# Row maxima of the attention scores: one bank at a time, or two banks in a pair

## The chip, the cores and the metric

The kernel runs on 8 cores of one Trainium2 chip, each with its own engines and its own share of the rows. TensorE multiplies, VectorE, ScalarE and GpSimd work elementwise, SyncE issues transfers. Each engine takes its instructions in order, and they wait for each other by semaphores. The metric is the device time in microseconds of the slowest core. The kernel before takes 455.24 us (median of 3 runs, 454.01 to 456.9).

## What is computed

A block of a transformer: gated cross-attention of 1024 query rows a batch to 2048 keys (4 batches, 512 channels, 16 heads of 32), then a gated sparse feed-forward part. Cut to the attention:

```python
q = _heads(x_q @ Wq.T + bq)
k = _heads(x_k @ Wk.T + bk)
v = _heads(x_v @ Wv.T + bv)
scores = jnp.einsum('bhqw,bhkw->bhqk', q, k) / np.sqrt(W)
scores = scores - 10000.0 * (1.0 - m)
p = jax.nn.softmax(scores, axis=-1)
h = jnp.einsum('bhqk,bhkw->bhqw', p, v)
x = x + jnp.tanh(g_xattn[0]) * h
```

The feed-forward part takes for each of 32 blocks the one of 64 columns whose gating score is largest; the change doesn't touch it.

## The kernel before

A core has 512 query rows (4 tiles of 128, ST = 4) of one batch and all 2048 keys (4 chunks of 512, CC = 4). The 16 heads make 4 groups of 4 (GROUPS, HG). Three stages follow each other: project (projections, and the maxima of the first group and most of the second), attend, ffn.

The softmax subtracts the maximum of each row ahead of the exponential. Attention itself works on transposed scores (keys on partitions, queries along a row), where a row maximum can't be taken along the row. So the scores are made twice: once as queries x keys only to take their maxima (matmul L962, reduction L895), and once as keys x queries for the exponential (matmul L979), into which the maxima go as one more row of the operand.

`LATER` lists the maxima that attend takes: 16 of group 1, and 64 each of groups 2 and 3, 144 in all, each a matmul of 128x512 into a PSUM bank and a reduction of it to one column. Three entries are "turn": the 16 maxima a query has in a group are brought into a row (reduction L899, transposition on TensorE L959, copy L891, transfer by SyncE). The turn of group g has to be done before attend starts on that group.

attend runs over 32 units, u = 0 to 31, 8 a group. A unit has two halves of 128 keys each, and a half four heads. What TensorE does in a unit, in order:

- 8 score matmuls (L979, q = 0 to 7) into a ring of 3 banks. Matmul n waits until exponential n - 3 (`exp_done`) is taken. ScalarE takes the exponentials in order (L866).
- the entries of `LATER` that fall to this unit (`items_of`: 146 entries over units 0 to 22, so 6 or 7 a unit), dealt out evenly behind the score matmuls. They use two banks in turn (`SLOT_RING` = 2); entry n waits for `slot_free` of entry n - 2.
- after q = 2 and q = 6 the products of the former unit's probabilities with V, four matmuls in four column groups (L989).
- after every second unit the column sums for the softmax's denominator (L995), for which GpSimd has added three of four heads (L818, L823, L828) and VectorE the fourth (L913).

VectorE reads the slots in the order of `LATER`, and puts the two additions of the former unit between them: the first after entry 2 (or half of the entries, if that is less), the second after entry 5 (`SHARE_AT`). Every eighth unit it copies its sum (L920). The last turn stands alone in unit 23. From unit 24 the slots are gone, and the score ring has a fourth bank.

Of the kernel before, what the change touches and what calls it, by code (L numbers as in the profile page):

```python
# [17 lines left out]
ALU = mybir.AluOpType  # L18
AX_X = mybir.AxisListType.X

P = 128
# [13 lines left out]
HG = P // W  # L35
GROUPS = H // HG
CC = SKV // N
JT = SKV // P
ST = N // P
# [4 lines left out]
HI0, HI1, LO, MASK_ROW, ONE_ROW, ROWS = 0, W, 2 * W, 3 * W, 3 * W + 1, 3 * W + 2  # L44
# [6 lines left out]
def item_column(h, s, c):  # L51

    return (h * ST + s) * CC + c


def chunk_items(g, c):
    return [("max", g, c, h, s) for h in range(HG) for s in range(ST)]

LEAD = 2


SETS = [(c, g, s) for c, g in ((0, 0), (0, 1), (1, 0), (1, 1), (2, 0), (3, 0), (2, 1)) for s in range(ST)]
TURN_AFTER = SETS.index((CC - 1, 0, ST - 1))

LATER = chunk_items(1, CC - 1)
for _g in range(2, GROUPS):
    _next = [item for c in range(CC) for item in chunk_items(_g, c)]
    LATER += _next[:LEAD] + [("turn", _g - 1)] + _next[LEAD:]  # L70
LATER += [("turn", GROUPS - 1)]

# [598 lines left out]
def attend(nc, ident, banks, x, bv, stacks, V, maxima, neg_max, shift, shift_loaded, w_spilled, spill_stored,  # L671
# [7 lines left out]
    K, Q = stacks  # L679
# [2 lines left out]
    QUADS = UNITS // 2  # L682
    QUADS_OF = PAIRS // 2
    SCORES = 2 * HG
    SCORE_RING, SLOT_RING, SUM_BANK, O_BANK, DEN_BANK = 3, 2, 5, 6, 7
    SLOT_BANK = SCORE_RING


# [4 lines left out]
    SPREAD = PAIRS * (GROUPS - 1) - 1  # L693
    EVEN = len(LATER) - 1
    items_of = [list(range(EVEN * u // SPREAD, EVEN * (u + 1) // SPREAD)) if u < SPREAD else [] for u in range(UNITS)]
    items_of[SPREAD] = [EVEN]

    SHARE_AT, VALUES_AT = (2, 5), 2

    TURN_AT = HG  # L700

# [11 lines left out]
    def pool_heads(g):  # L713

        return HG - 1 if g < GROUPS - 1 else HG // 2

    def sum_banks(g):
        return banks[:, SUM_BANK + 1 - (HG - pool_heads(g)):SUM_BANK + 1, :]

    with ExitStack() as ctx:  # L720
# [3 lines left out]
        def sem(name):  # L724
            return ctx.enter_context(nc.semaphore(name))
# [23 lines left out]
        slot_filled = sem("slot_filled")  # L749
        slot_free = sem("slot_free")  # L750
# [11 lines left out]
        def slot_of(entry):  # L762
            return LATER.index(entry)

        with nc.Block() as block:
# [118 lines left out]
            @block.vector  # L884
            def _(dve):
                def slot(n):
                    kind, g = LATER[n][:2]
                    bank = banks[:, SLOT_BANK + n % SLOT_RING, :]
                    dve.wait_ge(slot_filled, n + 1)
                    if kind == "turn":  # L890
                        dve.tensor_copy(shift[:, g, :], bank[0:HG * ST, 0:P]).then_inc(slot_free, 1)  # L891
                        return
                    _, _, c, h, s = LATER[n]
                    column = item_column(h, s, c)
                    dve.tensor_reduce(maxima[:, g, column:column + 1], bank, AX_X, ALU.max).then_inc(slot_free, 1)  # L895
                    if LATER[n] == chunk_items(g, CC - 1)[-1]:

                        dve.wait_ge(slot_free, n + 1)
                        dve.tensor_reduce(neg_max[:, 0:HG * ST], maxima[:, g, :].rearrange("p (r c) -> p r c", c=CC),  # L899
                                          AX_X, ALU.max, negate=True).then_inc(neg_max_ready, 1)  # L900

                def add(u, jj):

                    g, p = divmod(u, PAIRS)
                    total, terms = sum_banks(g), probs[:, u % 2, jj, pool_heads(g):HG, :]
                    dve.wait_ge(exp_done, SCORES * u + HG * (jj + 1))
                    if p == 0 and jj == 0:
                        if g > 0:
                            dve.wait_ge(sum_copied, g)
                        dve.tensor_copy(total, terms).then_inc(dve_summed, 1)  # L910
                        return
                    dve.wait_ge(dve_summed, 2 * u + jj)
                    dve.tensor_tensor(total, total, terms, ALU.add).then_inc(dve_summed, 1)  # L913

                def copy_sum(g):

                    dve.wait_ge(dve_summed, 2 * PAIRS * (g + 1) - (g == GROUPS - 1))
                    if g > 0:
                        dve.wait_ge(den_done, QUADS_OF * g)
                    dve.tensor_copy(quad_sum[:, g % 2, pool_heads(g):HG, :], sum_banks(g)).then_inc(sum_copied, 1)  # L920

                dve.memset(selector[:], 0.0).then_inc(zeros_ready, 1)
                dve.wait_ge(zeros_ready, 1)
                for g in range(GROUPS):
                    dve.memset(selector[:, g, g:g + 1], 1.0).then_inc(selector_ready, 1)
                for u in range(UNITS):
                    todo = items_of[u]
                    shares = [min(at, len(todo) // 2 if jj == 0 else len(todo)) for jj, at in enumerate(SHARE_AT)]
                    for at in range(len(todo) + 1):
                        for jj in range(2):  # L930
                            if u > 0 and shares[jj] == at:
                                add(u - 1, jj)
                        if at < len(todo):
                            slot(todo[at])
                    if u % PAIRS == 0 and u > 0:
                        copy_sum(u // PAIRS - 1)
                    if u == ZERO_AT:

                        dve.wait_ge(exp_done, SCORES * PAIRS * (GROUPS - 1))
                        dve.memset(m2_2[0:DL, :], 0.0).then_inc(m2_zeros, 1)  # L940
                        dve.wait_ge(mb_hi, 1)
                        dve.tensor_tensor(mb_h[:, 1, :], mb_f[:], mb_h[:, 0, :], ALU.subtract).then_inc(mb_lo, 1)
                    if u == HI_AT:
                        dve.wait_ge(m2_loaded, 16 * 2)
                        dve.tensor_copy(m2_2[DL:2 * DL, :], m2_f[DL:2 * DL, :]).then_inc(m2_hi, 1)
                add(UNITS - 1, 0)
                copy_sum(GROUPS - 1)

            @block.tensor
            def _(pe):  # L950
                def slot(n):
                    kind, g = LATER[n][:2]
                    bank = banks[:, SLOT_BANK + n % SLOT_RING, :]
                    if n >= SLOT_RING:
                        pe.wait_ge(slot_free, n - SLOT_RING + 1)
                    if kind == "turn":

                        pe.wait_ge(neg_max_ready, g)
                        pe.transpose(bank[:, 0:P], neg_max[:], ident[:]).then_inc(slot_filled, 1)  # L959
                        return  # L960
                    _, _, c, h, s = LATER[n]
                    pe.matmul(bank, Q[0:ONE_ROW, g, h, s * P:(s + 1) * P], K[0:ONE_ROW, h, c, g, :],  # L962
                              start=True, stop=True).then_inc(slot_filled, 1)

                def scores(u, q):

# [43 lines left out]
                for u in range(UNITS):  # L1010
                    todo = items_of[u]
                    for q in range(SCORES):
                        scores(u, q)
                        if u == SPREAD and q == TURN_AT:
                            slot(EVEN)
                        elif u < SPREAD:
                            for n in todo[len(todo) * q // SCORES:len(todo) * (q + 1) // SCORES]:
                                slot(n)
                        if q % HG == VALUES_AT and u > 0:
                            values(u - 1, q // HG)  # L1020

                    if u % 2 and u > 1:
                        denominators(u // 2 - 1)
# [379 lines left out]
def build(nc, x, ctxT, mask, g_attn, g_ffn, WqT, bq, WkT, bk, WvT, bv, m1, m2, mb, w1, w2, b2, out):  # L1403
    with ExitStack() as ctx:
        def sb(name, shape, dt):
# [29 lines left out]
        w1_l = sb("w1_l", [P, KT, DFF // N, N], F16)  # L1435
        w1_h, w2_h, w2_l = (K[:, :, :, g, :] for g in range(3))
        attend(nc, ident, banks, x, bv, (K, Q), V, maxima, neg_max, shift, shift_loaded, w_spilled, spill_stored,
               x_f, heads, den, gate, w1_h, w1_l, w2_h, w2_l, m1, m2, mb, m1_f, m1_h, m1_l, m2_f, m2_1, m2_2, m1_ready, m2_ready, bias_ready)
        ffn(nc, ident, banks, (K, Q), V, x_f, heads, den, gate, m1_h, m1_l, m2_1, m2_2, m1_ready, m2_ready, bias_ready, b2,
# [44 lines left out]
```

## Time and profile before

| | us |
|---|---|
| median of 3 runs | 455.24 |
| the profiled execution | 453.42 |
| its span, first to last instruction of the slowest core (core 7) | 451.6 |
| spans of the eight cores | 443.3 to 451.6 |

The profile is of core 7. Its page gives for each engine the time in which an instruction was running. TensorE ("PE" there) has weight loads apart ("PEld"), and the end of a matmul is modelled, so matmuls 0.22 us apart are shown 0.38 us long and overlap; start times tell more than lengths. Attention runs from 138.4 us to about 328 us of the span. L with a number is a line of the kernel.

### The profile page before, as it was taken

What the parts mean: (1) busy time and instruction counts of PE and PEld (TensorE: products, weight loads), DVE (VectorE), ACT (ScalarE), POOL (GpSimd) and SP (SyncE); (2) the same over time, 40 slices, a digit from 0 to 9 for tenths busy, and PEclk for the clock granted to TensorE, in tenths of its full rate; (3) what the DMA queues carried; (4) which work ended last, traced back from release to release, by engine and by line L of the source; (5) the groups of instructions that cost most, each with busy time, mean ns of one, the idle gap of its engine ahead of it and who ended that gap; (6) DMA issues with size and microseconds to landing.
All of it is one profiled execution on the core that took longest, in us unless ns stands there. A gap on an engine that the chain in (4) does not pass through costs nothing. (4 is left out here: it accounts for less than half of the span.)

```text
span 451.6 us, 6038 instructions; the slowest of 8 cores (443.3 to 451.6 us)
## 1 busy us (share of the span) xinstructions
PE 406.1 (90%) x2150; PEld 148.8 (33%) x2150; DVE 348.6 (77%) x682; ACT 212.1 (47%) x369; POOL 245.9 (54%) x127
## 2 busy tenths in 40 slices
PE   1999999999916799999999999999937799999997
PEld 0343343343401122222222222222223454555543
DVE  2648998999925588898888888568548979989782
ACT  3454426434143667677767667898920111111100
POOL 1074467998442678998989799888842001001000
PEclk9999999999976899999999999999977999999999
DMA  7989999999935500050005000350000000000000
GB/s 192 280 228 253 238 154 308 310 295 312 326 127 153 193 1 1 14 174 0 2 1 188 0 1 0 89 173 21 1 24 1 0 1 19 6 0 25 0 25 23
DMA packets 25422, 46.98 MB, mean 104 GB/s; under 512 B 4256, under 2 KB 14128, under 8 KB 25136
## 3 DMA queue, kind: packets, MB, share of 16 engines
q1 hardware_dynamic: 20784, 29.81, 24.1%
q0 software_dynamic: 4608, 16.78, 12.4%
q8 instruction: 17, 0.28, 0.3%
q14 instruction: 13, 0.11, 0.1%
HBM read 29.11 MB, written 9.44 MB: 85 GB/s over the span
## 5 line engine op out<-in xcount | busy, mean ns | idle before, releaser
L866 ACT ACTIVATE probs<-banks 128x512 f32<-128x512 f32 x256 | 135.0, 600 | 53.1 <-PE banks L979 51.7
L895 DVE TENSOR_REDUCE maxima<-banks 128x1 f32<-128x512 f32 x144 | 93.7, 687 | 23.8 <-PE banks L962 23.0
L979 PE MATMUL banks<-Q_stack,K_stack 98*128 98x512 f16 x256 | 86.2, 391 | 15.2 <-PEq L271 12.1
L494 DVE CUSTOM_DVE_ANT_0 banks<-banks,mask_b 128x512 f32<-128x512 f32 x112 | 73.9, 723 | 5.8 <-PE banks L653 5.8
L989 PE MATMUL banks<-probs,V 128*32 128x512 f32 x512 | 69.5, 608 | 0.6 <-ACT heads L854 0.6
L818 POOL TENSOR_TENSOR quad_sum<-probs 128x1536 f32<-128x1536 f32 (+1 forms) x16 | 50.8, 3175 | 27.7 <-ACT probs L866 27.7
L962 PE MATMUL banks<-K_stack,Q_stack 97*128 97x512 f16 x144 | 56.7, 394 | 1.6 <-DVE maxima L895 0.6
L979 PEld LDWEIGHTS banks<-Q_stack,K_stack 98*128 98x128 f16 x256 | 22.9, 98 | 104.1 <-ACT probs L866 74.0
L913 DVE TENSOR_TENSOR banks<-banks,probs 128x512 f32<-128x512 f32 (+1 forms) x59 | 48.3, 818 | 9.9 <-ACT probs L866 9.6
L823 POOL TENSOR_TENSOR quad_sum<-quad_sum,probs 128x1536 f32<-128x1536 f32 (+1 forms) x16 | 50.8, 3176 | 5.0 <-ACT probs L866 2.9
L828 POOL TENSOR_TENSOR quad_sum<-quad_sum,probs 128x1536 f32<-128x1536 f32 (+1 forms) x15 | 48.5, 3233 | 2.5 <-ACT probs L866 0.4
L1157 ACT ACTIVATE aT_h<-banks 128x512 f16<-128x512 f32 x16 | 9.6, 597 | 79.3 <-PE banks L1363 79.3
L1134 POOL TENSOR_TENSOR V<-V,b_g 128x512 f32<-128x512 f32 x4 | 5.0, 1266 | 71.3 <-DVE V L1203 57.4
L368 POOL TENSOR_TENSOR spill_pair<-stage,spill_pair 128x1024 f16<-128x1024 f32 x8 | 17.7, 2207 | 14.3 <-ACT spill_pair L437 14.3
L118 PE MATMUL banks<-K_stack 128*128 128x512 f16 x64 | 24.8, 387 | 0.0
L119 PE MATMUL banks<-w_l,K_stack 128*128 128x512 f16 x64 | 24.8, 387 | 0.0
L120 PE MATMUL banks<-K_stack 128*128 128x512 f16 x64 | 24.7, 386 | 0.0
L118 PE MATMUL banks<-K_stack,aT_h 128*128 128x512 f16 x64 | 24.2, 379 | 0.3
L118 PE MATMUL banks<-wv_pair,pair_h 128*128 128x512 f16 x64 | 24.4, 382 | 0.0
L119 PE MATMUL banks<-wv_pair,pair_h 128*128 128x512 f16 x64 | 24.3, 379 | 0.0
L120 PE MATMUL banks<-wv_pair,pair_l 128*128 128x512 f16 x64 | 24.3, 379 | 0.0
L119 PE MATMUL banks<-K_stack,aT_h 128*128 128x512 f16 x64 | 24.3, 379 | 0.0
(164 smaller groups left out, 626.3 us busy)
## 6 DMA issues: line engine op xcount, KB each, us to landing
stage<-in_w POOLq DMA_DIRECT2D x16, 512.0 KB, 11.5
K_stack<-w_spilled SPq DMA_DIRECT2D x6, 1024.0 KB, 7.2
stage<-in_ctxT SPq DMA_DIRECT2D x8, 512.0 KB, 9.1
K_stack<-out_h SPq DMA_DIRECT2D x32, 128.0 KB, 7.6
w_spilled<-wq_pair POOLq DMA_DIRECT2D x8, 512.0 KB, 9.8
w_spilled<-spill_pair POOLq DMA_DIRECT2D x8, 512.0 KB, 8.7
K_stack<-V SPq DMA_DIRECT2D x16, 128.0 KB, 7.8
w_l<-w_spilled SPq DMA_DIRECT2D x2, 1024.0 KB, 11.4
```

The source lines that it names most:

```text
L118: pe.matmul(out, lh, rh, start=start and k == tiles[0], stop=False)
L119: pe.matmul(out, lh, rl, start=False, stop=False)
L120: last = pe.matmul(out, ll, rh, start=False, stop=stop and k == tiles[-1])
L494: dve.tensor_tensor_reduce(out=bank, in0=bank, in1=mask_b[:, c * N:(c + 1) * N], scale=1.0, scalar=LOWEST, op0=ALU.add, op1=ALU.max, accum ...
L818: pool.tensor_tensor(total[:, 0:own], probs[:, 0, 0, 0:own], probs[:, 0, 1, 0:own], ALU.add).then_inc(pool_summed, 1)
L823: pool.tensor_tensor(total[:, 0:own], total[:, 0:own], probs[:, 1, 0, 0:own], ALU.add).then_inc(pool_summed, 1)
L828: pool.tensor_tensor(total[:, 0:own], total[:, 0:own], probs[:, 1, 1, 0:own], ALU.add).then_inc(pool_summed, 1)
L866: act.activation(probs[:, u % 2, jj, h, :], banks[:, score_bank(SCORES * u + q), :], ACT.Exp).then_inc(exp_done, 1)
L895: dve.tensor_reduce(maxima[:, g, column:column + 1], bank, AX_X, ALU.max).then_inc(slot_free, 1)
L962: pe.matmul(bank, Q[0:ONE_ROW, g, h, s * P:(s + 1) * P], K[0:ONE_ROW, h, c, g, :], start=True, stop=True).then_inc(slot_filled, 1)
L979: pe.matmul(banks[:, score_bank(n), :], K[0:ROWS, h, j // ST, g, j % ST * P:(j % ST + 1) * P], Q[0:ROWS, g, h, :], start=True, stop=True). ...
L989: last = pe.matmul(banks[h * W:(h + 1) * W, O_BANK, :], V[:, 2 * p + jj, g * P + h * W:g * P + (h + 1) * W], probs[:, u % 2, jj, h, :], st ...
```

## The change

The maxima of two neighbouring query tiles of one head and one key chunk become one entry of `LATER`: 72 pairs and 3 turns are 75 entries, 74 of them over units 0 to 22, so 3 or 4 a unit. For a pair TensorE fills both slot banks with two matmuls and signals once; VectorE reads both banks with one reduction of 128 x 2 x 512 to two columns. There is one set of two banks, so an entry waits for `slot_free` of the entry just before it. `LEAD` and `SHARE_AT` are given in pairs.

```diff
-def chunk_items(g, c):
-    return [("max", g, c, h, s) for h in range(HG) for s in range(ST)]
+def chunk_pairs(g, c):
+    return [("max", g, c, h, s) for h in range(HG) for s in range(0, ST, 2)]
...
-LEAD = 2
+LEAD = 1
...
-    SHARE_AT, VALUES_AT = (2, 5), 2
+    SHARE_AT, VALUES_AT = (1, 3), 2
...
-                    bank = banks[:, SLOT_BANK + n % SLOT_RING, :]
                     dve.wait_ge(slot_filled, n + 1)
...
-                    dve.tensor_reduce(maxima[:, g, column:column + 1], bank, AX_X, ALU.max).then_inc(slot_free, 1)
+                    dve.tensor_reduce(maxima[:, g, column:column + CC + 1:CC], banks[:, SLOT_BANK:SLOT_BANK + SLOTS, :],
+                                      AX_X, ALU.max).then_inc(slot_free, 1)
...
-                    if n >= SLOT_RING:
-                        pe.wait_ge(slot_free, n - SLOT_RING + 1)
+                    if n > 0:
+                        pe.wait_ge(slot_free, n)
...
-                    pe.matmul(bank, Q[0:ONE_ROW, g, h, s * P:(s + 1) * P], K[0:ONE_ROW, h, c, g, :],
-                              start=True, stop=True).then_inc(slot_filled, 1)
+                    for i in range(SLOTS):
+                        last = pe.matmul(banks[:, SLOT_BANK + i, :], Q[0:ONE_ROW, g, h, (s + i) * P:(s + i + 1) * P],
+                                         K[0:ONE_ROW, h, c, g, :], start=True, stop=True)
+                    last.then_inc(slot_filled, 1)
```

TensorE's order in a unit without sums behind it (unit 6), from q = 3 on. Before, the score matmuls (K_stack and Q_stack at L979), single maxima matmuls (L962) and the products with V (L989):

```order
L979 MATMUL banks<-Q_stack,K_stack 128x512 [waits exp_done]
L962 MATMUL banks<-K_stack,Q_stack 128x512 [waits slot_free]
L979 MATMUL banks<-Q_stack,K_stack 128x512 [waits exp_done] x2
L962 MATMUL banks<-K_stack,Q_stack 128x512 [waits slot_free]
L979 MATMUL banks<-Q_stack,K_stack 128x512 [waits exp_done]
L962 MATMUL banks<-K_stack,Q_stack 128x512 [waits slot_free]
L989 MATMUL banks<-probs,V 32x512 [waits exp_done]
L989 MATMUL banks<-probs,V 32x512 x3
```

And changed (the same statements are at L981, L963 and L991), from q = 3 to the first pair of the next unit:

```order
L981 MATMUL banks<-Q_stack,K_stack 128x512 [waits exp_done] x3
L963 MATMUL banks<-K_stack,Q_stack 128x512 [waits slot_free]
L963 MATMUL banks<-K_stack,Q_stack 128x512
L981 MATMUL banks<-Q_stack,K_stack 128x512 [waits exp_done]
L991 MATMUL banks<-probs,V 32x512 [waits exp_done]
L991 MATMUL banks<-probs,V 32x512 x3
L981 MATMUL banks<-Q_stack,K_stack 128x512 [waits exp_done]
L963 MATMUL banks<-K_stack,Q_stack 128x512 [waits slot_free]
L963 MATMUL banks<-K_stack,Q_stack 128x512
L981 MATMUL banks<-Q_stack,K_stack 128x512 [waits exp_done] x3
L963 MATMUL banks<-K_stack,Q_stack 128x512 [waits slot_free]
L963 MATMUL banks<-K_stack,Q_stack 128x512
```

The maxima matmuls move together in twos, with three score matmuls and with or without a group of V between one pair and the next; only the first of a pair waits. Between the last pair of this unit and the first of the next there are three score matmuls alone.

VectorE's order in the same part. Before, and changed (reductions of maxima, and additions of the former unit's probabilities):

```order
L895 TENSOR_REDUCE maxima<-banks 128x1 [waits slot_filled] x3
L913 TENSOR_TENSOR banks<-banks,probs 128x512 [waits dve_summed,exp_done]
L895 TENSOR_REDUCE maxima<-banks 128x1 [waits slot_filled] x3
L913 TENSOR_TENSOR banks<-banks,probs 128x512 [waits dve_summed,exp_done]
```

```order
L914 TENSOR_TENSOR banks<-banks,probs 128x512 [waits dve_summed,exp_done]
L895 TENSOR_REDUCE maxima<-banks 128x2 [waits slot_filled]
L914 TENSOR_TENSOR banks<-banks,probs 128x512 [waits dve_summed,exp_done]
L895 TENSOR_REDUCE maxima<-banks 128x2 [waits slot_filled] x2
L914 TENSOR_TENSOR banks<-banks,probs 128x512 [waits dve_summed,exp_done]
```

Three reductions a unit stand where six stood, one ahead of the first addition and two ahead of the second.

## Rows read from the trace of the kernel before

**Rows 1.** Page, part 1: busy us, share of the span, instructions.

```profile
PE 406.1 (90%) x2150; PEld 148.8 (33%) x2150; DVE 348.6 (77%) x682; ACT 212.1 (47%) x369; POOL 245.9 (54%) x127
```

**Rows 2.** Stretches: length; busy PE, PEld, DVE, ACT, POOL; granted clock; DMA share, GB/s.

```profile
150.00:162.00 12.00, 11.87 (x60) 2.89 (x60) 9.97 (x18) 8.39 (x16) 8.44 (x3) 0.88 0.28 91
...
167.40:278.10 110.70, 109.45 (x605) 27.99 (x604) 95.78 (x154) 77.63 (x147) 99.54 (x33) 1.00 0.12 39
```

**Rows 3.** Timeline, PE: start, us, operation; V0 of units 4, 22, 23.

```profile
167.38 1.07 PE L989 MATMUL banks<-probs,V 128*32 128x512 f32 x8
...
278.12 1.07 PE L989 MATMUL banks<-probs,V 128*32 128x512 f32 x8
...
283.82 1.07 PE L989 MATMUL banks<-probs,V 128*32 128x512 f32 x8
```

**Rows 4.** Timeline, PE, from 209 to 217 us, in parts.

```profile
209.51 0.39 PE L962 MATMUL banks<-K_stack,Q_stack 97*128 97x512 f16 x1
...
212.82 0.39 PE L962 MATMUL banks<-K_stack,Q_stack 97*128 97x512 f16 x1
213.14 1.07 PE L989 MATMUL banks<-probs,V 128*32 128x512 f32 x8
214.14 0.39 PE L979 MATMUL banks<-Q_stack,K_stack 98*128 98x512 f16 x1
214.37 0.38 PE L962 MATMUL banks<-K_stack,Q_stack 97*128 97x512 f16 x1
214.68 1.06 PE L995 MATMUL banks<-quad_sum,selector 128*32 128x512 f32 x6
215.67 0.61 PE L979 MATMUL banks<-Q_stack,K_stack 98*128 98x512 f16 x2
216.11 0.38 PE L962 MATMUL banks<-K_stack,Q_stack 97*128 97x512 f16 x1
```

**Rows 5.** Timeline, DVE, at three places; in brackets the idle time before.

```profile
199.63 1.88 DVE L895 TENSOR_REDUCE maxima<-banks 128x1 f32<-128x512 f32 x3
201.42 0.69 DVE L913 TENSOR_TENSOR banks<-banks,probs 128x512 f32<-128x512 f32 x1
...
208.76 1.94 DVE L895 TENSOR_REDUCE maxima<-banks 128x1 f32<-128x512 f32 x3 [0.17 <-PE banks L962]
...
214.78 0.69 DVE L895 TENSOR_REDUCE maxima<-banks 128x1 f32<-128x512 f32 x1 [0.23 <-PE banks L962]
```

**Rows 6.** Waits between 167.4 and 278.1 us: total, times, longest.

```profile
PEld banks L979 <- ACT probs L866: 42.6, 64, 0.8
...
DVE maxima L895 <- PE banks L962: 15.3, 34, 1.1
PEld banks L962 <- DVE maxima L895: 11.6, 32, 0.9
```

**Rows 7.** Groups by form, 138 to 330 us, VectorE: busy us, mean ns, idle before.

```profile
L895 DVE TENSOR_REDUCE maxima<-banks 128x1 f32<-128x512 f32 x144 | 93.7, 687 | 23.8 <-PE banks L962 23.0
L913 DVE TENSOR_TENSOR banks<-banks,probs 128x512 f32<-128x512 f32 x45 | 31.0, 690 | 1.1 <-ACT probs L866 1.0
L913 DVE TENSOR_TENSOR banks<-banks,probs 128x1024 f32<-128x1024 f32 x14 | 17.2, 1232 | 8.8 <-ACT probs L866 8.6
...
L920 DVE COPY quad_sum<-banks 128x512 f32<-128x512 f32 x3 | 2.1, 684 | 0.0
...
L891 DVE CAST shift<-banks 16x128 f16<-16x128 f32 x3 | 0.8, 272 | 1.0 <-PE banks L959 1.0
```

**Rows 8.** Timeline, PE, units 1 and 2, from 145 to 155.1 us.

```profile
145.09 1.07 PE L989 MATMUL banks<-probs,V 128*32 128x512 f32 x8
149.05 0.39 PE L979 MATMUL banks<-Q_stack,K_stack 98*128 98x512 f16 x1 [2.89 <-ACT probs L866]
...
151.84 1.54 PE L989 MATMUL banks<-probs,V 128*32 128x512 f32 x8
...
155.03 1.07 PE L989 MATMUL banks<-probs,V 128*32 128x512 f32 x8
```

**Rows 9.** Waits over the whole span: total, times, longest.

```profile
ACT mb_h L872 <- DMA mb_f<-in_mb: 4.2, 1, 4.2
```

More of the change, by code:

```diff
@@ L53, in item_column @@
     return (h * ST + s) * CC + c
-def chunk_items(g, c):
-    return [("max", g, c, h, s) for h in range(HG) for s in range(ST)]
-LEAD = 2
+def chunk_pairs(g, c):
+    return [("max", g, c, h, s) for h in range(HG) for s in range(0, ST, 2)]
+LEAD = 1
 SETS = [(c, g, s) for c, g in ((0, 0), (0, 1), (1, 0), (1, 1), (2, 0), (3, 0), (2, 1)) for s in range(ST)]
 TURN_AFTER = SETS.index((CC - 1, 0, ST - 1))
-LATER = chunk_items(1, CC - 1)
+LATER = chunk_pairs(1, CC - 1)
 for _g in range(2, GROUPS):
-    _next = [item for c in range(CC) for item in chunk_items(_g, c)]
+    _next = [pair for c in range(CC) for pair in chunk_pairs(_g, c)]
     LATER += _next[:LEAD] + [("turn", _g - 1)] + _next[LEAD:]
@@ L684, in attend @@
     SCORES = 2 * HG
-    SCORE_RING, SLOT_RING, SUM_BANK, O_BANK, DEN_BANK = 3, 2, 5, 6, 7
+    SCORE_RING, SLOTS, SUM_BANK, O_BANK, DEN_BANK = 3, 2, 5, 6, 7
     SLOT_BANK = SCORE_RING
@@ L887, in slot @@
                     kind, g = LATER[n][:2]
-                    bank = banks[:, SLOT_BANK + n % SLOT_RING, :]
                     dve.wait_ge(slot_filled, n + 1)
                     if kind == "turn":
-                        dve.tensor_copy(shift[:, g, :], bank[0:HG * ST, 0:P]).then_inc(slot_free, 1)
+                        dve.tensor_copy(shift[:, g, :], banks[0:HG * ST, SLOT_BANK, 0:P]).then_inc(slot_free, 1)
                         return
@@ L894, in slot @@
                     column = item_column(h, s, c)
-                    dve.tensor_reduce(maxima[:, g, column:column + 1], bank, AX_X, ALU.max).then_inc(slot_free, 1)
-                    if LATER[n] == chunk_items(g, CC - 1)[-1]:
+                    dve.tensor_reduce(maxima[:, g, column:column + CC + 1:CC], banks[:, SLOT_BANK:SLOT_BANK + SLOTS, :],
+                                      AX_X, ALU.max).then_inc(slot_free, 1)
+                    if LATER[n] == chunk_pairs(g, CC - 1)[-1]:
                         dve.wait_ge(slot_free, n + 1)
@@ L952, in slot @@
                     kind, g = LATER[n][:2]
-                    bank = banks[:, SLOT_BANK + n % SLOT_RING, :]
-                    if n >= SLOT_RING:
-                        pe.wait_ge(slot_free, n - SLOT_RING + 1)
+                    if n > 0:
+                        pe.wait_ge(slot_free, n)
                     if kind == "turn":
                         pe.wait_ge(neg_max_ready, g)
-                        pe.transpose(bank[:, 0:P], neg_max[:], ident[:]).then_inc(slot_filled, 1)
+                        pe.transpose(banks[:, SLOT_BANK, 0:P], neg_max[:], ident[:]).then_inc(slot_filled, 1)
                         return
                     _, _, c, h, s = LATER[n]
-                    pe.matmul(bank, Q[0:ONE_ROW, g, h, s * P:(s + 1) * P], K[0:ONE_ROW, h, c, g, :],
-                              start=True, stop=True).then_inc(slot_filled, 1)
+                    for i in range(SLOTS):
+                        last = pe.matmul(banks[:, SLOT_BANK + i, :], Q[0:ONE_ROW, g, h, (s + i) * P:(s + i + 1) * P],
+                                         K[0:ONE_ROW, h, c, g, :], start=True, stop=True)
+                    last.then_inc(slot_filled, 1)
                 def scores(u, q):
```

## The prediction

> **What bounds the kernel now.** I first read the busy shares of the page [rows 1]: TensorE 90%, VectorE 77%, ScalarE 47%, GpSimd 54%. The row maxima are only in the attention stage, so the next view is the summary of one stretch, 167.40 to 278.10 us [rows 2]. There TensorE is busy 109.45 of 110.70 us at the full clock, and VectorE 95.78. The stretch is 18 units (u = 4 to 21), since V0 of unit 4 starts at 167.38 and V0 of unit 22 at 278.12 [rows 3]: 110.74/18 = 6.15 us a unit. (V0 and V1 are the two groups of four L989 matmuls of a unit, S one score matmul, m one maxima matmul, P a pair of them, D the group at L995.)
>
> A "busy" TensorE is not yet one without waits, so I read the start times [rows 4]. S or m to the next one: 0.22 us (two S from 215.67, then m at 216.11). Before V it is 0.32, so 0.10 more (212.82 to 213.14), and from V to the next matmul 1.00 (213.14 to 214.14). D costs 0.31 ahead and 0.99 behind (214.37, 214.68, 215.67), so it adds 1.08. A unit of 8 S, 114/18 = 6.33 m, two V and half a D is thus 14.33 x 0.22 + 2 x 1.10 + 0.54 = 5.89 us; it takes 6.15. TensorE issues nearly all the time and loses only 0.26 us a unit, some 5 us in all. VectorE's reads come every 0.597 us when it doesn't wait (three from 199.63, the next work at 201.42, [rows 5]), so it needs 6.33 x 0.597 + 2 x 0.60 = 4.98 of 6.15. The waits of this stretch say the same [rows 6]: 11.6 us of weight loads held by L895, 15.3 us of VectorE waiting for L962, each in 30-odd short pieces. TensorE's stream is the bound, and two slot banks hide VectorE behind it.
>
> **What the change does, part by part.**
>
> *Matmuls:* 144 before and after, 0.22 us each: nothing.
>
> *Reads:* 144 of 0.687 us become 72 of 128x1024. The trace has no such reduction. Bounds: twice today's row, 1.37 us, from above; from below 1.08, twice the growth per 512 elements (1232 - 690 = 542 ns, [rows 7]) with no fixed part. Nearest is the addition of the same two shapes, so I take 0.687 + 0.542 = 1.23 us. The next instruction on VectorE starts 0.09 before a read is over (0.687 against 0.597), so 1.14 apart. Per pair VectorE gains 1.194 - 1.14 = 0.05 us, 72 times: 4 us. VectorE is not the bound, so this is worth nothing by itself.
>
> On that price the Trainium skill ("VectorE: DVE Perf Modes", section "The TRN2 errata — SBUF-src ops pay a fixed extra latency per instruction") says that the latency lies between instructions and that one large tile pays it once; its table has 120 cycles beside the elements for a read from PSUM, which would free 0.125 us a pair, 9 us of VectorE. The spacing in rows 5 leaves only 0.06 us beside the elements, so the measurement decides for the small saving; by either figure the time freed is VectorE's.
>
> *The wait:* now an m waits for the read two slots back; afterwards a P waits for the read of the P just before, which fills the same two banks. Round trip from a P's first matmul: second matmul 0.22 later; read 0.41 after that (m at 214.37, read at 214.78, [rows 4, 5]); read 1.23; next matmul 0.06 after the read (first of three reads at 208.76, 0.69 long, m at 209.51). Sum **1.92 us**. Behind the waiting P stand in TensorE's queue the scores, V and D, and ScalarE waits for those scores.
>
> Whether 1.92 us is hidden depends on what TensorE has between two P. Take the first P of a unit at 0.
>
> - Three pairs (after S2, S5, S7): P1 0; V to 1.54; S3 S4 S5; P2 at 2.20 (free at 1.92). S6, V, S7; P3 at 4.18 (read of P2 2.83 to 4.06, free 4.12, just in time). Then only S S S: next P1 could be at 5.28 but is free at 4.18 + 1.92 = **6.10**. Wait 0.82. The two additions fall into VectorE's gaps (1.77 to 2.37, 5.95 to 6.55; pairs are filled at 2.83 and 6.73).
> - The same with D behind P3 (odd units): the next P1 comes at 5.28 + 1.08 = **6.36**, no wait. If the next unit has four pairs, its P1 stands one S earlier: 6.14.
> - Four pairs (after S1, S3, S5, S7): P2 1.98; only S S before P3, which is free at its read's end, 2.61 + 1.23 + 0.06 = 3.90 (could be 2.86, wait 1.04). S6, V, S7: P4 at 5.88. The addition ahead of its read costs nothing (filled 6.51). Next P1 7.80; with D 8.06. In unit 13 P2 is the transposition, which VectorE copies in 0.27 us [rows 7], so P3 hardly waits: 7.03.
>
> By the order of the changed kernel, four pairs stand in units 4, 9, 13, 18 and 22. For units 4 to 21: three pairs without D 7 x 6.10 = 42.7; with D 5 x 6.36 = 31.8 and 2 x 6.14 = 12.3; four pairs 7.80 + 8.06 + 7.03 + 7.80 = 30.7; and twice 0.46 where L920's copy, 128x512 as an addition and so 0.60 more on VectorE, delays a read (7.25 where its pair is filled at 6.73) and P2 behind it. Sum 118.4 against 110.74: **+7.7 us**.
>
> *Before unit 4:* TensorE stands still from about 146.1 to 149.05, as S3 of unit 1 waits for an exponential [rows 8], and ScalarE for mb_f's transfer [rows 9]; slot waits ahead of it vanish in that. From 149.05: V at 151.9, P3 at 153.55, P1 of unit 2 at 155.47, so V0 at 156.0 (now 155.03); P1 of unit 3, the transposition, 161.57; P1 of unit 4 after 5.92 at 167.49, V0 at 168.25 against 167.38: **+0.9**.
>
> *Unit 22:* P1 to V0 of unit 23 is 7.08 - 0.76 = 6.32, now 283.82 - 278.12 = 5.70 [rows 3]: **+0.6**. From unit 23 on no slot is left and nothing changes; the stage behind starts when attention ends, so the delay stays to the end.
>
> *The rest:* GpSimd (99.54 of 110.70 us busy) and ScalarE (77.63) [rows 2] keep their work and get a longer stretch for it, so neither becomes the bound.
>
> **Sum:** +7.7 + 0.9 + 0.6 = +9.2 us. The profiled execution (453.42, span 451.6) would become 462.6; on the median of 455.24 it gives 464.4, rounded to **464.2**. With a read of 1.08 about 17 waits are 0.15 shorter: -2.5, so +6.7. With 1.37 they grow by 2.4, and P3 too comes late, by 0.08 in some 14 units: +12.7.
>
> **The rivals.**
>
> *The waits eat a gain that I put at nothing (within 1%).* Some of the 0.82 us waits may fall where a score would have waited for its exponential anyway: the weight loads of L979 show 42.6 us of such holds [rows 6]. Against it: most of these 64 holds are the load waiting through V, whose next matmul starts at the same 1.00 after it [rows 4], so they are no loss. If rather more than half of +9.2 were covered, +4: 459.
>
> *Faster.* If VectorE's pace were what holds the stream (the 11.6 us held by L895 speak for it), freeing it would give back up to the 5 us lost: 450. It decides only if the round trip fits in the 1.10 us that TensorE has between P3 and the next P1; at 1.92, of which 1.08 is the least for the read alone, it doesn't.
>
> *The read costs its upper bound*, or an addition slips ahead of a filled pair: +12.7, 468.
>
> *The clock falls.* After the stop of 2.9 us ahead of 149.05 the stretch from 150.00 has 0.88 granted [rows 2], and the V there lasts 1.54 us and not 1.07 [rows 4, 8]: TensorE at the lower of its levels, 1.2 instead of 2.4 GHz. Waits of 0.8 and 1.0 us every 6 could bring that back. A unit at that level costs 14.33 x 0.22 for its single matmuls and 2.5 x 0.47 for V and D, 4.3 us more; for five units +21 on top, 485. Against it: 32 waits of 0.36 us on average lie in the stretch from 167.40, at 1.00 [rows 2, 6]. The Trainium skill ("TensorE: Matmul & The Clock Gate", "A second HAM failure mode: psum-queue depth-cycling") reports just this, a kernel cycling through PSUM banks whose short idle times between groups of matmuls made the clock swing; this trace shows it only after a stop of microseconds.
>
> **How the numbers follow.** My sum with its bounds down to the covered case (460 to 467): 72%. Upper bound or knock-on (467 to 472): 9%. Half covered, within 1%: 10%. Clock: 5%. Faster: 4%. The range 459.5 to 468.5 leaves out the clock, the fast case, and the ends of two others, about 2 in 10. One per cent (4.6 us) is about what a measurement of this kernel tells from no change; slower by more: 72 + 9 + 5 and the upper part of the covered case, 0.87; same 0.09; faster 0.04.
>
> **What would show it.** In the changed profile: 72 reductions with a mean near 1230 ns; idle VectorE before them up from 15 to some 30 us in units 4 to 21 (118.4 less 57 x 1.14 and 38 x 0.60); waits of TensorE for the reductions of 0.8 us once in each even unit, 1.0 in four-pair ones, none after a D; the spacing of V0 over two units near 12.5 us without and 14 with four pairs; clock 1.00; TensorE's total busy time unchanged, and from V0 of unit 23 to the end the same 168 us (283.82 to 451.6, [rows 3]). The prediction is wrong if the reduction is far below 1.1 us, if the hand-overs (0.41 and 0.06 us) differ for a pair of banks, or if the later stages take the delay up.

## The result, and the profile after

The changed kernel takes 461.92 us (median of 4 runs, 461.15 to 462.79) against 455.51 us before: ratio 1.0144, 95% interval 1.0111 to 1.0177. Measured once more, with more executions of both, it was 1.0161 (1.0116 to 1.0206). By the medians it is slower by 6.4 and 6.5 us in the two measurements (461.92 against 455.51, 462.96 against 456.42), by the second ratio by 7.3; forecast were 9.0 with a range of 459.5 to 468.5 us. Now and then the cores of a die show a lower clock for a whole execution; times and ratios from here on leave such executions out.

The profiled execution takes 462.79 us (span 461.0, core 7). Its page, part 1, against [rows 1]:

```profile
PE 408.0 (88%) x2150; PEld 149.5 (32%) x2150; DVE 344.0 (75%) x610; ACT 212.7 (46%) x369; POOL 245.9 (53%) x127
```

VectorE has 72 instructions less and 4.6 us less to do, TensorE about as much as before (408.0 against 406.1). The kernel got longer round them. The groups by form of VectorE, 136 to 345 us (busy us, mean ns, idle before), against [rows 7]:

```profile
L895 DVE TENSOR_REDUCE maxima<-banks 128x2 f32<-128x1024 f32 x72 | 88.2, 1226 | 40.4 <-PE banks L963 38.2
L914 DVE TENSOR_TENSOR banks<-banks,probs 128x512 f32<-128x512 f32 x45 | 31.0, 690 | 1.1 <-ACT probs L867 1.0
```

The pair's read is 1226 ns long (forecast 1230). The idle time ahead of the reads grew from 23.8 to 40.4 us: VectorE was given time and spends it waiting.

Where the time went is read from TensorE's starts. V0 of units 4, 22 and 23 (timeline, PE: start, length), against [rows 3]:

```profile
169.16 1.06 PE L991 MATMUL banks<-probs,V 128*32 128x512 f32 x8
...
286.89 1.06 PE L991 MATMUL banks<-probs,V 128*32 128x512 f32 x8
...
293.18 1.07 PE L991 MATMUL banks<-probs,V 128*32 128x512 f32 x8
```

| stretch, core 7 | before | changed | difference | forecast |
|---|---|---|---|---|
| start to V0 of unit 4 | 167.38 | 169.16 | +1.8 | +0.9 |
| V0 of unit 4 to V0 of unit 22 | 110.74 | 117.73 | +7.0 | +7.7 |
| V0 of unit 22 to V0 of unit 23 | 5.70 | 6.29 | +0.6 | +0.6 |
| V0 of unit 23 to the end | 167.8 | 167.8 | 0 | 0 |

From V0 of unit 4 to the end that is 284.2 us before and 291.8 changed, and it is the same on cores 0 and 7, whose V0 of unit 4 are 8.3 us apart before and 7.3 changed. One unit in full (unit 6, three pairs, no sums; timeline, PE, then DVE):

```profile
183.06 1.07 PE L991 MATMUL banks<-probs,V 128*32 128x512 f32 x8
184.06 0.82 PE L981 MATMUL banks<-Q_stack,K_stack 98*128 98x512 f16 x3
184.72 0.60 PE L963 MATMUL banks<-K_stack,Q_stack 97*128 97x512 f16 x2
185.15 0.38 PE L981 MATMUL banks<-Q_stack,K_stack 98*128 98x512 f16 x1
185.46 1.06 PE L991 MATMUL banks<-probs,V 128*32 128x512 f32 x8
186.46 0.39 PE L981 MATMUL banks<-Q_stack,K_stack 98*128 98x512 f16 x1
186.69 0.60 PE L963 MATMUL banks<-K_stack,Q_stack 97*128 97x512 f16 x2
187.12 0.81 PE L981 MATMUL banks<-Q_stack,K_stack 98*128 98x512 f16 x3
188.60 0.60 PE L963 MATMUL banks<-K_stack,Q_stack 97*128 97x512 f16 x2 [0.67 <-DVE maxima L895]
189.14 1.06 PE L991 MATMUL banks<-probs,V 128*32 128x512 f32 x8
```

```profile
185.35 1.23 DVE L895 TENSOR_REDUCE maxima<-banks 128x2 f32<-128x1024 f32 x1 [0.35 <-PE banks L963]
187.32 1.23 DVE L895 TENSOR_REDUCE maxima<-banks 128x2 f32<-128x1024 f32 x1 [0.74 <-PE banks L963]
```

The pair at 186.69 is read from 187.32 to 188.55, and the next pair may start at 188.60: 1.91 us after the one before. The three scores from 187.12 are issued by 187.78, so TensorE stands still for 0.82 us, once in this unit. The pair at 184.72 and that at 186.69 waited for nothing. The unit is 6.08 us (183.06 to 189.14); forecast 6.10.

### The profile page after: what moved, and what is told of

Its sections match the earlier page's. It is cut to its first block and busy times, and to the rows that moved or that the text cites. A ratio compares the mean times of both kernels' runs of the same rounds, so it can differ in the third digit from the quotient of the medians.

```text
span 461.0 us, 5966 instructions; the slowest of 8 cores (451.1 to 461.0 us)
## 1 busy us (share of the span) xinstructions
PE 408.0 (88%) x2150; PEld 149.5 (32%) x2150; DVE 344.0 (75%) x610; ACT 212.7 (46%) x369; POOL 245.9 (53%) x127
## 3 DMA queue, kind: packets, MB, share of 16 engines
q0 software_dynamic: 4608, 16.78, 11.6%
## 5 line engine op out<-in xcount | busy, mean ns | idle before, releaser
L895 DVE TENSOR_REDUCE maxima<-banks 128x2 f32<-128x1024 f32 x72 | 88.2, 1226 | 40.4 <-PE banks L963 38.2
L981 PE MATMUL banks<-Q_stack,K_stack 98*128 98x512 f16 x256 | 80.5, 398 | 13.6 <-PEq L272 11.8
L991 PE MATMUL banks<-probs,V 128*32 128x512 f32 x512 | 70.7, 618 | 0.6 <-ACT heads L855 0.6
L963 PE MATMUL banks<-K_stack,Q_stack 97*128 97x512 f16 x144 | 45.8, 401 | 11.5 <-DVE maxima L895 11.3
L981 PEld LDWEIGHTS banks<-Q_stack,K_stack 98*128 98x128 f16 x256 | 22.0, 100 | 103.8 <-ACT probs L867 69.0
L121 PE MATMUL banks<-K_stack,aT_l 128*128 128x512 f16 x64 | 24.3, 379 | 0.0
```

Of the source, the lines that this page charges most:

```text
L121: last = pe.matmul(out, ll, rh, start=False, stop=stop and k == tiles[-1])
L895: dve.tensor_reduce(maxima[:, g, column:column + CC + 1:CC], banks[:, SLOT_BANK:SLOT_BANK + SLOTS, :], AX_X, ALU.max).then_inc(slot_free, 1)
L981: pe.matmul(banks[:, score_bank(n), :], K[0:ROWS, h, j // ST, g, j % ST * P:(j % ST + 1) * P], Q[0:ROWS, g, h, :], start=True, stop=True). ...
L991: last = pe.matmul(banks[h * W:(h + 1) * W, O_BANK, :], V[:, 2 * p + jj, g * P + h * W:g * P + (h + 1) * W], probs[:, u % 2, jj, h, :], st ...
```

## The experiments

**One wait, two reads.** Is it the long read of two banks, or the single hand-over?

```diff
-                    dve.tensor_reduce(maxima[:, g, column:column + CC + 1:CC], banks[:, SLOT_BANK:SLOT_BANK + SLOTS, :],
-                                      AX_X, ALU.max).then_inc(slot_free, 1)
+                    for i in range(SLOTS):
+                        last = dve.tensor_reduce(maxima[:, g, column + i * CC:column + i * CC + 1], banks[:, SLOT_BANK + i, :],
+                                                 AX_X, ALU.max)
+                    last.then_inc(slot_free, 1)
```

> The changed kernel, but VectorE reads a pair by two reductions of 128x512 instead of one of 128x1024; the pair still has one signal and one wait. Theory (the single hand-over costs the time, not the form of the read): the two reads take 0.597 + 0.687 = 1.28 us instead of 1.23, the round trip is 1.97 instead of 1.92, so the time is that of the changed kernel plus about 1 us: 7 to 9 us above the kernel before, ratio 1.016 to 1.020. Rival (the long read itself or its two-bank access slows something): ratio back to 1.00 to 1.005.

Measured: ratio 1.0228 (1.0187 to 1.0269), 465.7 us, above the 1.016 to 1.020 expected. The loss doesn't go with the long read; it grows. A unit of three pairs without sums is 6.17 us instead of 6.08. But V0 of unit 4 to V0 of unit 22 takes 120.7 us, 3.0 more than changed, and the 0.05 of the round trip explains about 1. The rest is in one place, unit 9 (10.03 us, changed 8.33). Its stretches (length, busy PE, PEld, DVE, ACT, POOL, granted clock, DMA) and its second V:

```profile
200.00:204.00 4.00, 3.04 (x16) 0.78 (x16) 3.87 (x7) 2.03 (x4) 3.53 (x2) 1.00 0.15 45
204.00:208.00 4.00, 3.05 (x13) 0.54 (x13) 2.93 (x5) 1.68 (x3) 2.85 (x1) 0.74 0.00 0
208.00:212.00 4.00, 4.00 (x24) 0.92 (x22) 1.82 (x3) 1.92 (x4) 2.98 (x1) 0.84 0.00 0
```

```profile
205.09 0.61 PE L965 MATMUL banks<-K_stack,Q_stack 97*128 97x512 f16 x2 [0.95 <-DVE maxima L896]
205.53 0.38 PE L983 MATMUL banks<-Q_stack,K_stack 98*128 98x512 f16 x1
205.84 1.93 PE L993 MATMUL banks<-probs,V 128*32 128x512 f32 x8
```

After waits of 0.39 and 0.95 us close together the granted clock fell from 1.00 to 0.74, and V lasts 1.93 us, not 1.06: TensorE at 1.2 instead of 2.4 GHz. It happened on 3 of 8 cores (2, 5 and 7), each time in the same unit. In the changed kernel no core shows it after 160 us. So in units 4 to 21 the rival of the falling clock didn't occur, but a hand-over 0.06 us longer was enough to bring it.

**Matmuls in twos, one signal and one wait a bank.** The order of the changed kernel, the hand-over of the kernel before:

```diff
-                    if n > 0:
-                        pe.wait_ge(slot_free, n)
...
                     for i in range(SLOTS):
-                        last = pe.matmul(banks[:, SLOT_BANK + i, :], Q[0:ONE_ROW, g, h, (s + i) * P:(s + i + 1) * P],
-                                         K[0:ONE_ROW, h, c, g, :], start=True, stop=True)
-                    last.then_inc(slot_filled, 1)
+                        if n > 0:
+                            pe.wait_ge(slot_free, SIGNALS[n] if i or LATER[n - 1][0] == "turn" else SIGNALS[n] - 1)
+                        pe.matmul(banks[:, SLOT_BANK + i, :], Q[0:ONE_ROW, g, h, (s + i) * P:(s + i + 1) * P],
+                                  K[0:ONE_ROW, h, c, g, :], start=True, stop=True).then_inc(slot_filled, 1)
```

(SIGNALS holds how many signals were given ahead of entry n; VectorE waits and reads bank by bank.)

> The changed kernel's order on TensorE and VectorE (matmuls in twos, the same places), but each bank of the pair has its own signal, its own read of 128x512 and its own wait, as before the change. Theory: from one pair to the next the second matmul waits for 1.76 us (0.41 + 0.597 + 0.687 + 0.06 after the first matmul of the pair before) instead of the first for 1.92, so each wait is 0.38 shorter: some 15 waits, 6 us less than the changed kernel, ratio 1.000 to 1.006. Rival (it is the bunching of the matmuls, not the hand-over, that costs): ratio stays at 1.012 to 1.016.

Measured: ratio 1.0059 (1.0024 to 1.0095), 457.7 us; the stretch of 18 units 113.96 us, 3.8 less than changed and 3.2 more than before. More than half of the loss is gone, with all matmuls where the change put them. Unit 6 around the last pair:

```profile
184.14 0.81 PE L988 MATMUL banks<-Q_stack,K_stack 98*128 98x512 f16 x3
184.87 0.39 PE L971 MATMUL banks<-K_stack,Q_stack 97*128 97x512 f16 x1
185.47 0.39 PE L971 MATMUL banks<-K_stack,Q_stack 97*128 97x512 f16 x1 [0.21 <-DVE maxima L902]
185.79 1.07 PE L998 MATMUL banks<-probs,V 128*32 128x512 f32 x8
```

The pair before started at 183.70. Its first bank is free at once behind the scores, the second 1.77 us after (1.76 expected); the unit is 5.71 us.

**Half of the read.** The output isn't the attention's then: the maximum is taken over half of the keys.

```diff
-                    dve.tensor_reduce(maxima[:, g, column:column + CC + 1:CC], banks[:, SLOT_BANK:SLOT_BANK + SLOTS, :],
+                    dve.tensor_reduce(maxima[:, g, column:column + CC + 1:CC], banks[:, SLOT_BANK:SLOT_BANK + SLOTS, N // 2:N],
```

> The changed kernel with a read of the pair that takes only the second 256 columns of each bank (it leaves out half of the maximum), so 128x512 in one instruction, 0.69 us. Theory (the read's length stands in the round trip): round trip 1.38 instead of 1.92; in a unit of three pairs without sums the wait shrinks from 0.82 to 0.28 us, in one of four pairs from about 1.9 to 0.5; over the stage about 8.5 us less than the changed kernel, 2 us below the kernel before, ratio 0.993 to 0.999. Rival (matmuls in twos or the placement cost, the read is hidden): ratio stays at 1.012 or above.

Measured: ratio 1.0008 (0.9980 to 1.0037), 454.49 us, a little above the 0.993 to 0.999 expected; 18 units in 110.41 us, 7.3 less than changed (8.5 expected over somewhat more units) and 0.3 less than before. The read is 693 ns. Again unit 6:

```profile
184.71 0.60 PE L963 MATMUL banks<-K_stack,Q_stack 97*128 97x512 f16 x2
185.15 0.81 PE L981 MATMUL banks<-Q_stack,K_stack 98*128 98x512 f16 x3
186.10 0.61 PE L963 MATMUL banks<-K_stack,Q_stack 97*128 97x512 f16 x2
186.63 1.06 PE L991 MATMUL banks<-probs,V 128*32 128x512 f32 x8
```

From pair to pair 1.39 us (1.38 expected). It takes a read of half the length only to be level with the kernel before.

**Single maxima, but waiting for the read just before.** What a pair is worth where nothing is doubled:

```diff
-                    if n >= SLOT_RING:
-                        pe.wait_ge(slot_free, n - SLOT_RING + 1)
+                    if n > 0:
+                        pe.wait_ge(slot_free, n)
```

> The kernel before with single maxima, but each waits for the read just before it (as a pair does after the change), so the two banks no longer hide the read. Theory: from one maxima matmul to the next at least 0.41 + 0.69 + 0.06 = 1.16 us; three in a half unit that leaves 0.66 and 0.44 us between them make the half 3.86 instead of 2.71 us, over the stage some 50 us: ratio 1.09 to 1.13. If pairs cost because of their size and not because of the wait for the read just before, this one would be cheaper than the pairs: ratio below 1.014.

Measured: ratio 1.1320 (1.1260 to 1.1380), 514.61 us, just above the 1.09 to 1.13 expected. The half unit is 3.89 us (183.05 to 186.94):

```profile
183.05 1.06 PE L989 MATMUL banks<-probs,V 128*32 128x512 f32 x8
...
184.28 0.38 PE L962 MATMUL banks<-K_stack,Q_stack 97*128 97x512 f16 x1
...
185.45 0.39 PE L962 MATMUL banks<-K_stack,Q_stack 97*128 97x512 f16 x1 [0.35 <-DVE maxima L895]
...
186.62 0.39 PE L962 MATMUL banks<-K_stack,Q_stack 97*128 97x512 f16 x1 [0.57 <-DVE maxima L895]
186.94 1.07 PE L989 MATMUL banks<-probs,V 128*32 128x512 f32 x8
```

From one maxima matmul to the next it is 1.17 us each time. The wait for the read just before costs singles 60 us and pairs 7. A part of the 60 is the clock's: the granted clock of units 4 to 21 is 0.95 on average here (core 1, 179.2 to 337.2 us) and 1.00 with pairs; how large a part wasn't separated. Pairing is a good answer to a single buffer; the kernel before has no single buffer.

**Pairs placed for their round trip.** In units of three pairs the second moves from behind q = 5 to behind q = 4, the third from behind q = 7 to behind the second group of V:

```diff
-                        elif u < SPREAD:
+                        elif u < SPREAD and len(todo) == 3:
+                            if q in (2, 4):
+                                slot(todo[q // 2 - 1])
+                        elif u < SPREAD:
...
+                        if u < SPREAD and len(todo) == 3 and q == 6:
+                            slot(todo[2])
```

> The changed kernel, but in units of three pairs the second stands behind the score matmul q = 4 and the third behind the second group of V, so that each gap between two pairs but one holds a group of V. Theory (a pair can follow a pair only after 1.92 us, wherever the gap is): such a unit without sums takes 1.98 + 1.98 + 1.92 = 5.88 us instead of 6.10 (measured 6.08), one with sums 6.36 as before; V0 of unit 4 to V0 of unit 22 falls from 117.7 to about 116.3, ratio 1.008 to 1.014. Rival (scores now stand four in a row and wait for their exponentials): no gain or a loss, 117.7 or more.

Measured in the profile: such a unit is 5.86 us (184.40 to 190.26, V0 to V0), one with sums 6.33, 18 units 116.42 us: what was expected, to 0.1 us. The ratio, 1.0155 (1.0116 to 1.0194), lies above the 1.008 to 1.014 expected and doesn't show the 1.3 us gained, which are less than the width of its interval. The scores do wait, as the rival said, but inside the time in which the next pair would wait anyway:

```profile
187.80 0.61 PE L963 MATMUL banks<-K_stack,Q_stack 97*128 97x512 f16 x2
188.24 0.81 PE L981 MATMUL banks<-Q_stack,K_stack 98*128 98x512 f16 x3
189.31 0.39 PE L981 MATMUL banks<-Q_stack,K_stack 98*128 98x512 f16 x1 [0.26 <-ACT probs L867]
189.72 0.61 PE L963 MATMUL banks<-K_stack,Q_stack 97*128 97x512 f16 x2
```

Pair to pair is 1.92 us here too. With it goes a floor that I hadn't worked out before: 72 pairs of 1.92 us are 138 us over the stage, and two turns come on top, while the kernel before does its 23 units in about 141 (6.15 each). So a placement of pairs in one set of two banks could at best come out about level, and only if TensorE nowhere had more than 1.92 us to do between two of them.

**A third slot bank.** For the kernel before, with VectorE's running sum in SBUF to free a bank:

```diff
-    SCORE_RING, SLOT_RING, SUM_BANK, O_BANK, DEN_BANK = 3, 2, 5, 6, 7
+    SCORE_RING, SLOT_RING, SUM_BANK, O_BANK, DEN_BANK = 3, 3, 5, 6, 7
...
-        return banks[:, SUM_BANK + 1 - (HG - pool_heads(g)):SUM_BANK + 1, :]
+        return head_sum[:] if g < GROUPS - 1 else banks[:, SUM_BANK - 1:SUM_BANK + 1, :]
...
+        head_sum = sb("head_sum", [P, 1, N], F32)
```

> The kernel before with single maxima and three slot banks instead of two; the third bank comes from VectorE's running sum of one head, which lies in SBUF for the first three groups. Theory: the 0.26 us a unit that TensorE loses to slot waits go, over 22 units 5 to 6 us: ratio 0.987 to 0.991, maxima matmuls wait for nothing. Rival (the additions in SBUF get dearer beside GpSimd's, and VectorE, busy 81% of the time now, sets the pace): ratio 1.00 or above, additions longer than 0.69 us.

Measured: ratio 1.0893 (1.0841 to 1.0944), 496.37 us. The rival won, and by far more than it asked for: the additions last 1914 ns on average instead of 690. To part the two halves of the edit, the sum alone was moved and the ring left at two:

> The kernel before with VectorE's running sum of one head in SBUF instead of a PSUM bank (first three groups), and still two slot banks: the one half of the run with three slot banks. If the sum in SBUF is what made that run slow, its additions are near 1914 ns again (690 in PSUM) and the ratio is 1.07 or above, with stretches of the lower clock in attention. If the third bank or the ring did it, the ratio is near 1.00 and the additions stay below 0.8 us.

Measured: ratio 1.1022 (1.0961 to 1.1082), 500.0 us, additions of 1773 ns. So the sum's place alone brings the whole loss, and with the third bank it is about 1.3 per cent less. As the additions differ too (1914 and 1773 ns), how much of that is the bank's stays open, and whether it would give anything where the additions aren't in the way wasn't tried. The section on the hardware shows what the additions wait for.

**Another dealing of the single maxima.** Six a unit, and the seventh of eight units behind sums, where TensorE spends 1.08 us more:

```diff
-    items_of = [list(range(EVEN * u // SPREAD, EVEN * (u + 1) // SPREAD)) if u < SPREAD else [] for u in range(UNITS)]
+    SEVENS, BASE = (3, 5, 7, 11, 13, 15, 19, 21), 6
+    starts = [BASE * u + sum(s < u for s in SEVENS) for u in range(SPREAD + 1)]
+    assert starts[-1] == EVEN
+    items_of = [list(range(starts[u], starts[u + 1])) if u < SPREAD else [] for u in range(UNITS)]
...
-                            for n in todo[len(todo) * q // SCORES:len(todo) * (q + 1) // SCORES]:
+                            for n in todo[BASE * q // SCORES:BASE * (q + 1) // SCORES]:
...
                         denominators(u // 2 - 1)
+                    if u < SPREAD:
+                        for n in todo[BASE:]:
+                            slot(n)
```

> The kernel before with another dealing of the single maxima over the units: six a unit, and eight units with sums behind them (3, 5, 7, 11, 13, 15, 19, 21) take a seventh, put behind the sums. Theory (TensorE's time is issue time plus slot waits, and most of the waits stand in the units with a seventh entry): two units take 4 x 2.71 + 1.08, and 0.22 for the seventh, so V0 of unit 4 to V0 of unit 22 shrinks from 110.7 us to about 108.7; ratio 0.993 to 0.997. Rival (the waits just move): 110.7 and ratio 1.000.

Measured: ratio 0.9938 (0.9904 to 0.9971), 451.87 us; 18 units in 109.27 us, 1.5 less than before, and 0.6 less in unit 22; from V0 of unit 4 to the end 282.2 us (284.2 before). It beats both kernels, the one before by 0.3 to 1.0 per cent. Units 4 and 5, of which the second has sums and a seventh entry, take 12.16 us together (V0 of unit 4 at 166.00, of unit 6 at 178.16), where 12.14 were expected. A unit with sums and a seventh entry is 6.73 us, where one of the kernel before (unit 5) is 7.03. It is the same reading of TensorE's stream from the other side: part of what the kernel before still loses, it loses where an entry comes too soon after the one two back.

**The changed kernel once more.**

> The changed kernel once more, to narrow its ratio and to see the part ahead of unit 4 again. In both profiles the stretch from V0 of unit 4 to the end is fixed (284.2 us before, 291.8 changed, on each core looked at), so 7.6 us or a ratio of 1.017 should show in the medians if the part ahead costs nothing more, 1.020 if it costs the 0.9 us of the prediction or more. Rival (the first measurement's 1.0144 is the better value, as something ahead of unit 4 gives about 1 us back): 1.012 to 1.016.

Measured: ratio 1.0161 (1.0116 to 1.0206), 462.96 us; 18 units in 117.72 us, V0 of unit 4 to the end 291.8. Both expected values lie in the interval, so this doesn't decide between them. What it repeats is the stage itself, to 0.01 us.

## Why the prediction was right, and where its sizes were off

**TensorE's stream is the bound** and VectorE's saved time is worth nothing by itself: right. VectorE has 4.6 us less to do, and the time rose.

**The read, 1.23 us; the round trip, 1.92 us:** right; 1226 ns, and 1.91 us from pair to pair (186.69 to 188.60). The hand-overs of 0.41 and 0.06 us hold for two banks. The experiments with the read halved and with own signals moved this round trip to 1.39 and 1.77 and took 7.3 and 3.8 us from the 18 units; that ties the loss to the wait. The bunching of the matmuls shows no cost of its own: with the read halved they stand in the same twos, and the 18 units are as short as before.

**Which gaps hide it:** right for each kind of unit. Three pairs 6.08 (6.10 forecast), with sums 6.33 (6.36), and 7.57 from V0 to V0 for the four pairs of unit 4, where 7.80 from pair to pair is 7.58 so measured. In that unit the wait ahead of the third pair is 1.04 us (the two scores from 170.82 are issued by 171.26):

```profile
170.38 0.60 PE L963 MATMUL banks<-K_stack,Q_stack 97*128 97x512 f16 x2
170.82 0.59 PE L981 MATMUL banks<-Q_stack,K_stack 98*128 98x512 f16 x2
172.30 0.60 PE L963 MATMUL banks<-K_stack,Q_stack 97*128 97x512 f16 x2 [0.89 <-DVE maxima L895]
```

**The sum of units 4 to 21:** +7.0 where +7.7 was forecast. Each unit was set 0.02 or 0.03 too long (starts are 0.22 apart in the rows, but two of them 0.43 or 0.44), which makes 0.4; and of the two delays by L920's copy, set at 0.46 each, unit 9 shows it (201.76 to 210.09, 8.33 us; 8.30 with the delay) and unit 17 only half of it.

**Ahead of unit 4:** the mis-sized term. +0.9 was forecast, this profile has +1.8. The forecast left out what the waits and the clock do to the first unit. The stretch from 150 us, against [rows 2], and V0 and V1 of unit 1, against [rows 8]:

```profile
150.00:162.00 12.00, 11.44 (x49) 2.83 (x48) 7.04 (x8) 7.29 (x14) 7.35 (x3) 0.77 0.36 113
```

```profile
145.49 1.94 PE L991 MATMUL banks<-probs,V 128*32 128x512 f32 x8
...
151.84 1.94 PE L991 MATMUL banks<-probs,V 128*32 128x512 f32 x8
```

V1 starts at 151.84 in both, after the same transfer, but lasts 1.94 us and not 1.54. And V0 lasts 1.94 us where it lasted 1.07: TensorE is still at the lower clock at the end of unit 0, ahead of the stop for the transfer. The first score of attention on core 7, before and changed:

```profile
138.41 1.01 PE L979 MATMUL banks<-Q_stack,K_stack 98*128 98x512 f16 x2 [12.13 <-PEq L271]
```

```profile
136.21 1.44 PE L981 MATMUL banks<-Q_stack,K_stack 98*128 98x512 f16 x3 [11.79 <-PEq L272]
```

From there to V0 of unit 1 it is 6.68 us before and 9.28 changed. All cores of the profiles show this:

| first score of attention to V0 of unit 1 | us, on the eight cores | that V0 lasts |
|---|---|---|
| before | 6.4 to 7.2 (mean 6.75) | 1.06 or 1.07 us on all eight |
| changed | 9.3 on seven, 8.0 on one (mean 9.13) | 1.83 to 1.94 us on seven |
| changed, repeated | 9.3 on seven, 8.0 on one (mean 9.13) | 1.59 to 1.94 us on seven |
| own signals | 6.8 to 7.5 (mean 7.18) | 1.06 or 1.07 us on all eight |

TensorE enters attention at the lower clock after 12 us without work (core 7). Before, it is at the full clock on all cores by that V0; with the wait of a pair it is still at 1.2 GHz there on seven cores of eight, and with own signals and the matmuls in the same places on none. On the eighth core, where the clock came up in time, the unit takes 8.0 us: about 1.3 us more than before are slot waits, and the lower clock adds about as much on the others. The forecast had slot waits vanish in the stop behind. On core 7 they do; on core 6, which hardly stops, V1 of unit 1 comes 12.7 us after the first score, where it was 10.0. From V0 of unit 1 to V0 of unit 4 the mean of the eight cores is 19.9 us before, and 20.0 and 19.9 changed.

How much of it reaches the metric stays open. The medians differ by 6.4 and 6.5 us, less than the 7.6 that the part from V0 of unit 4 on makes alone. V0 of unit 4 falls anywhere from 158.2 to 167.4 us on the cores before and from 159.3 to 169.2 changed, and the metric takes the last of the eight. Over all executions of the repeated measurement the mean span of the eight cores grew by 8.7 us, the mean time of an execution by 6.8, so the slowest core lost less than a core on average.

**Later stages:** nothing taken up, 167.8 us in both. **VectorE's idle time:** 22.8 us ahead of the reads in the stretch, where I had given 30. Of 118.30 us VectorE is busy 93.70, so all its idle time is 24.6. My sum took 1.14 and 0.60 us for a read and an addition, the spacing of instructions that follow each other at once; one that is followed by a wait runs its full 1.23 or 0.69. The waits of TensorE are 25 us (15.5 in the weight loads, 9.5 in matmuls) against 11.6 before; they grew by more than the stretch did (7.0), so not all of this waiting is lost time:

```profile
DVE maxima L895 <- PE banks L963: 22.8, 40, 1.0
PEld banks L963 <- DVE maxima L895: 15.5, 16, 1.4
...
PE banks L963 <- DVE maxima L895: 9.5, 13, 0.9
```

```profile
169.20:287.50 118.30, 108.71 (x614) 28.35 (x613) 93.70 (x98) 78.47 (x148) 100.28 (x33) 1.00 0.11 36
```

**The rivals.** Nothing of the waits was covered, and VectorE's pace didn't hold the stream. The clock stayed at 1.00 in the stretch from unit 4 on, came up later than before at the start of attention, and fell from 1.00 in the run with two reads: the swing between two clocks in a kernel that cycles through PSUM banks, which the Trainium skill reports ("TensorE: Matmul & The Clock Gate", "A second HAM failure mode: psum-queue depth-cycling"), is shown by that run (0.74 granted, V of 1.93 us), not by units 4 to 21 of the changed kernel.

## What to carry to other kernels

Merging two buffers into one larger hand-over halves the signals and takes away the double buffering; add up the round trip (second fill, hand-over, whole read, hand-over) and hold it against each gap that the filling engine has between two fills, in its real order. If the filling engine is the bound and the reading one has slack, the saved overhead is worth nothing and every gap that is too short is paid in full. Look at the first unit by itself: where the engine has just stood still, the same waits can keep its clock down; waits and clock made that unit 2.4 us longer here, on the mean of the cores. Extra work goes where the engine that waits has something long to do anyway, as the seventh maxima behind the sums showed.

## What the runs showed of the hardware

An addition of VectorE with both inputs in SBUF stands still while GpSimd works on SBUF. In the run with the sum alone in SBUF (timeline, DVE, then POOL):

```profile
177.51 0.67 DVE L914 TENSOR_TENSOR head_sum<-head_sum,probs 128x512 f32<-128x512 f32 x1
180.27 2.65 DVE L914 TENSOR_TENSOR head_sum<-head_sum,probs 128x512 f32<-128x512 f32 x1
184.64 2.12 DVE L914 TENSOR_TENSOR head_sum<-head_sum,probs 128x512 f32<-128x512 f32 x1
```

```profile
178.93 3.44 POOL L819 TENSOR_TENSOR quad_sum<-probs 128x1536 f32<-128x1536 f32 x1 [3.69 <-ACT probs L867]
182.51 3.70 POOL L824 TENSOR_TENSOR quad_sum<-quad_sum,probs 128x1536 f32<-128x1536 f32 x1
```

At 177.51 GpSimd is idle and the addition takes 0.67 us. That of 180.27 ends at 182.92, 0.55 us after GpSimd's instruction ends at 182.37; that of 184.64 ends at 186.76, again 0.55 after 186.21. It waits for the end of the whole instruction and then runs. The same addition with its sum in PSUM takes 690 ns beside the same GpSimd. The Trainium skill says so ("SBUF — State Buffer", "Who interferes with whom": a VectorE instruction with two SBUF inputs contends with a GpSimd instruction that reads SBUF, and the pair of ports is an exclusive lock); these rows agree. Moving the sum to SBUF made this kernel 10% longer. Not all of that is the additions' own time: TensorE waits more, and the granted clock of units 4 to 21 is 0.92 there (172.9 to 319.7 us) and 1.00 before.
